# A gated MLP with split fp32 weights on eight cores: heads of the extra weights, tails of x, four PSUM banks for turned rows and an earlier LayerNorm

**Trace summary.** One profiled execution on the slowest core, in us unless ns is written; L12 is line 12 of the kernel. 1 busy time (PEld: TensorE's weight loads), 2 busy tenths in 40 slices (PEclk: granted clock), 3 DMA queues, 4 the chain that ended last, 5 costly groups with the idle time before them and its releaser, 6 DMA issues. The chain is left out here.

```text
span 959.3 us, 10466 instructions; the slowest of 8 cores (936.6 to 959.3 us)
## 1 busy us (share of the span) xinstructions
PE 812.3 (85%) x3420; PEld 449.5 (47%) x3420; DVE 722.1 (75%) x914; ACT 478.0 (50%) x774; POOL 599.7 (63%) x461
## 2 busy tenths in 40 slices
PE   3389889899889766977989869979798898989998
PEld 2343334334332222423444328867576786655455
DVE  6379989999799979997999981774655552667674
ACT  4554775665564553664777743433334221334352
POOL 3048778999889867887999973333333480255163
PEclk9758767979765555956999989989999998989799
DMA  7431734345163461330702009723432359336001
GB/s 222 103 84 44 176 85 91 100 121 141 45 142 111 84 169 44 84 82 22 164 23 67 34 11 280 203 67 108 123 110 66 110 168 241 75 77 165 2 2 44
DMA packets 69782, 98.10 MB, mean 102 GB/s; under 512 B 7008, under 2 KB 29792, under 8 KB 69728
## 3 DMA queue, kind: packets, MB, share of 16 engines
q1 hardware_dynamic: 69728, 97.44, 38.2%
HBM read 68.51 MB, written 25.17 MB: 98 GB/s over the span
## 5 line engine op out<-in xcount | busy, mean ns | idle before, releaser
L479 POOL TENSOR_TENSOR s_hc<-s_h,s_C_in 128x512 f32<-128x512 f32 x256 | 328.1, 1305 | 94.3 <-DVE s_h L808 82.5
L671 ACT ACTIVATE s_dt_ps<-s_dt_ps,s_negA 128x512 f32<-128x512 f32 x256 | 167.7, 660 | 135.4 <-PE s_dt_ps L967 133.9
L983 PE MATMUL s_dtx_ps<-s_both_in,s_spread 64*128 64x512 f32 x256 | 142.9, 591 | 58.3 <-DVE s_dtxB L791 40.4
L791 DVE TENSOR_TENSOR s_dtxB<-s_dtx_ps,s_B_in 128x512 f32<-128x512 f32 x224 | 150.4, 671 | 33.4 <-PE s_dtx_ps L983 30.2
L967 PE MATMUL s_dt_ps<-s_both_in,s_spread 64*128 64x512 f32 x256 | 158.3, 618 | 20.4 <-DVE s_h L808 20.3
L808 DVE TENSOR_TENSOR_SCAN s_h<-s_dt_ps,s_carry,s_dtxB 128x512 f32<-128x512 f32 x128 | 161.0, 1270 | 9.7 <-issue 9.7
L808 DVE TENSOR_TENSOR_SCAN s_h<-s_dt_ps,s_dtxB 128x512 f32<-128x512 f32 x128 | 155.3, 1213 | 5.5 <-DVE s_dtxB L791 5.3
L983 PEld LDWEIGHTS s_dtx_ps<-s_both_in,s_spread 64*128 64x128 f32 x256 | 53.9, 228 | 153.5 <-DVE s_dtxB L791 92.1
L1362 POOL TENSOR_TENSOR s_w_tail<-s_raw,s_w_head 128x1536 fp32r<-128x1536 f32 x14 | 51.1, 3649 | 100.6 <-ACT s_w_head L1258 100.6
L991 PE MATMUL s_y_ps<-s_hc,s_gather 128*32 128x512 f32 x512 | 95.5, 829 | 2.9 <-POOL s_hc L479 2.9
L967 PEld LDWEIGHTS s_dt_ps<-s_both_in,s_spread 64*128 64x128 f32 x256 | 57.6, 225 | 80.1 <-DVE s_h L808 70.9
(11 more groups left out here) (340 smaller groups left out, 1543.4 us busy)
## 6 DMA issues: line engine op xcount, KB each, us to landing
s_C_in<-C_s SPq DMA_DIRECT2D x32, 256.0 KB, 7.9
both_s<-s_parts SPq DMA_DIRECT2D x28, 256.0 KB, 3.0
s_both_in<-both_s SPq DMA_DIRECT2D x28, 256.0 KB, 6.5
s_k_stack<-k_s SPq DMA_DIRECT2D x12, 512.0 KB, 8.3
k_s<-s_kq_out SPq DMA_DIRECT2D x8, 512.0 KB, 3.2
s_raw<-gate_w SPq DMA_DIRECT2D x14, 256.0 KB, 4.1
s_raw<-up_w SPq DMA_DIRECT2D x14, 256.0 KB, 4.7
s_raw<-down_w SPq DMA_DIRECT2D x14, 256.0 KB, 5.0
```

The lines of the kernel that those rows point to most:

```text
L479: nc.gpsimd.tensor_tensor(hc[:, w % 8], h[:, w % 8], C_in[:, it % 2, v % 4], ALU.mult).then_inc(multiplied, 1)
L671: nc.scalar.activation(decay(w), decay(w), ACT.Exp, scale=negA[:, i:i + 1]).then_inc(exp_done, 1)
L791: nc.vector.tensor_tensor(dtxB[:, w % BRING], dtx_ps[:, POSITION[w] % 2], B_in[:, it % 2], ALU.mult).then_inc(b_done, 1)
L983: nc.tensor.matmul(dtx_ps[:, n % 2], spread[64:P, q], both_in[64:P, u, r, :], start=True, stop=True).then_inc(dtx_ready, 1)
```

**Timings so far.**

| | us |
|---|---|
| median of 3 runs | 965.32 |
| lowest, highest | 956.72, 966.80 |
| the profiled execution | 961.06 |
| its span, slowest core (core 3) | 959.3 |
| spans of the 8 cores | 936.6 to 959.3 |
| busy on core 3: PE, DVE, POOL, ACT | 812.3, 722.1, 599.7, 478.0 |
| granted TensorE clock, mean by core | 0.834 to 0.859 |

**Task.**

```python
x = x + attn_ref(layernorm(x), ...)      # Mamba, then h + mlp, see below
x = x + ffn_ref(layernorm(x), ...)       # causal attention with 16 heads of 32

def _forward(hidden_states, ...):        # the first block
    h = hidden_states + _mamba(_rmsnorm(hidden_states, norm1_w), ...)
    xn = _rmsnorm(h, norm2_w)            # 1024 rows x 512
    mlp = silu(xn @ gate_w.T) * (xn @ up_w.T) @ down_w.T   # 1408 hidden channels
    return h + mlp

def _L0_ffn_ref(x, Wa, Wp, w_std, w_rec):       # how the second block's weights are made
    s_std, s_rec = sqrt(clip(w_std, 1e-8)), sqrt(clip(w_rec, 1e-8))
    # columns of Wa for q and k scaled per head; the last 8 of each head's 32
    # channels are swapped between q and k where w_rec > 0.1; v is left as it is
```

**Change tried.**

- The split of an extra's head on ScalarE moves from the end of its set's turn to the next set's turn, behind that set's silu.
- At the change of halves VectorE does the four tails of x first, and then the sum of the first half's rows (`first_rows`) and the scale `q_sr`, which were ahead of them.
- The turned rows 2 and 3 of x go to the two banks of `gu_ps` in place of the two banks of `row_ps` again, and wait for the silu and the product of the last set of the first half. The product `down` of set 10 comes behind all four turns instead of behind the first two.
- The LayerNorm of the first half's rows (statistics, square root, scaling) moves from f = 7 to f = 6 of the second half, ahead of that turn's extra on VectorE and ahead of the next set's split on ScalarE.

```diff
-    NEXT_F, TURN_F = 7, (8, 9)
+    NEXT_F, TURN_F = 6, (8, 9)
...
+        turn_bank = lambda s: row_ps[:, s, :] if s < 2 else gu_ps[:, s - 2, :]
...   # ScalarE; head_x and VectorE's tail_x read turn_bank(s) in place of row_ps[:, s % 2, :]
                             nc.scalar.activation(gu, gu_ps[:, 0, :], ACT.Silu).then_inc(sg_done, 1)
+                            if ("extra", n - NF - 2) in ITEMS:
+                                split_extra(n - NF - 2)
                             act.wait_ge(gu_done, m + 1)
...
+                        if t == UP - 1 and f == NEXT_F:
+                            act.wait_ge(next_norm, 3)
+                            nc.scalar.activation(std[:, :], msq[:, :], ACT.Sqrt).then_inc(next_norm, 1)
                         if HIDDEN + 1 < n + 2 < SETS:
                             split_set(n + 2)
-                        if ("extra", n - NF - 1) in ITEMS:
-                            split_extra(n - NF - 1)
                         if t == UP - 1:
-                            if f == NEXT_F:
-                                act.wait_ge(next_norm, 3)
-                                nc.scalar.activation(std[:, :], msq[:, :], ACT.Sqrt).then_inc(next_norm, 1)
...   # VectorE
                         tail_x(s)
                     if t:
+                        first_rows()
                         dve.wait_ge(down_done, NF * t)
                         dve.wait_ge(xh_done, 2)
                         nc.vector.tensor_tensor(X[t - 1][:, :, :], X[t - 1][:, :, :], acc_ps[:, :, :], ALU.add).then_inc(x1_done, 1)
+                        dve.wait_ge(s_ready, 2)
+                        nc.vector.tensor_scalar(q_sr[:, :, :], s_sr[:, :, :], float(HD) ** -0.5, None, ALU.mult).then_inc(s_ready, 1)
...
+                        if t == UP - 1 and f == NEXT_F:
+                            next_layer_norm()
                         if ("extra", n - NF - 1) in ITEMS:
                             if EXTRAS[n - NF - 1][0] == "qk":
                                 mix_qk(EXTRAS[n - NF - 1][1])
                             tail_extra(n - NF - 1)
                         if t == UP - 1:
-                            if f == NEXT_F:
-                                next_layer_norm()
...
-                            if f == NF - 1:
-                                first_rows()
-                                dve.wait_ge(s_ready, 2)
-                                nc.vector.tensor_scalar(q_sr[:, :, :], s_sr[:, :, :], float(HD) ** -0.5, None, ALU.mult).then_inc(s_ready, 1)
...   # TensorE
                 def turn(s):
                     pe.wait_ge(hn_done, s + 1)
                     if s >= 2:
-                        pe.wait_ge(x_tail_done, s - 1)
+                        pe.wait_ge((sg_done, gu_done)[s - 2], NF - HIDDEN)
                     else:
                         pe.wait_ge(h_done, NS + s - 1)
                     for c in range(NC):
-                        last = nc.tensor.transpose(row_ps[:, s % 2, P * c:P * (c + 1)], H[:, s, P * c:P * (c + 1)], ident[:, :])
+                        last = nc.tensor.transpose(turn_bank(s)[:, P * c:P * (c + 1)], H[:, s, P * c:P * (c + 1)], ident[:, :])
...
                         turn(s)
-                        if s == 1:
+                        if s == NS - 1:
                             down(NF - 1)
```

More of the change, by code:

```diff
@@ L1298, in head_x @@
                     act.wait_ge(up_ready, NF - HIDDEN)
-                    nc.scalar.activation(x_head[:, :, cols], row_ps[:, s % 2, :].rearrange("p (c t) -> p c t", c=NC),
+                    nc.scalar.activation(x_head[:, :, cols], turn_bank(s).rearrange("p (c t) -> p c t", c=NC),
                                          ACT.Copy).then_inc(x_head_done, 1)
@@ L1416, in tail_x @@
                     cols = slice(P * s, P * (s + 1))
-                    nc.vector.tensor_tensor(x_tail[:, :, cols], row_ps[:, s % 2, :].rearrange("p (c t) -> p c t", c=NC),
+                    nc.vector.tensor_tensor(x_tail[:, :, cols], turn_bank(s).rearrange("p (c t) -> p c t", c=NC),
                                             x_head[:, :, cols].bitcast(F32), ALU.subtract).then_inc(x_tail_done, 1)
```

**Forecast.** In the MLP's second half the two raw slots' serial rounds, not TensorE throughout, were taken to set the pace. Terms 7.8 + 2.1 + 0.5 = 10.4 us, from 965.3 to about 955; predicted 955.5 us, range 949 to 962.

**Effect.** Change in run time: -0.96%.

The kernel is faster by 1.0%: 949.59 us against 958.82 us for the kernel before (15 runs each), ratio 0.9904 with a 95% interval of 0.9886 to 0.9922, that is 7.5 to 10.9 us. The forecast was 955.5 us from a median of 965.32, a ratio of 0.9898. That median came from 3 runs; 15 runs put the kernel before 6.5 us lower, so the forecast time is 5.9 us too long, though the forecast difference (9.8 us) is near the measured one (9.2 us).

The account below looks back on a forecast made before the run.

Parts of the forecast that it names:

- The gap at the change of halves: TensorE around the gate at the change of halves: 5.3 us of waiting and 2.5 us of lowered clock saved.
- The pace of the sets: MLP's second half: serial rounds of the two raw slots keep sets 11.47 us apart; moved heads shorten neither round.
- First wrong term: Extras' heads behind the next silu in the MLP's second half: gate products start earlier, gaining 0 to 1 us.
- Second wrong term: Norm one set earlier, late in the half: about 2.5 us saved, less 0.4 for a later head of set 19.
- The way to the other side: Earlier norm pushes two late set rounds 4 us each and lower clock returns elsewhere: 969 us; slower given 0.04.

**Why the prediction was right, and where two of its terms were wrong.**

**The main cause.** The change makes the kernel 1.0% faster (958.8 to 949.6 us) because x's tails no longer stand behind the row sums and the scale on VectorE when TensorE needs them at the change of halves. With the tails put back behind those two operations, and all the rest as changed, the kernel took 0.9986 of the time before, against 0.9904: 6.6 of the 7.8 us won up to the head of set 14 were lost again. With only the change at the halves (order on VectorE, banks, place of the down product), the section from the silu of set 10 to the last sum of the MLP took 117.7 us against 126.4 before (means over cores, one profiled execution of each kernel); with the moved heads and the earlier norm as well it took 119.2. So the gain is that of the change of halves, and the other two parts gave none by these timelines.

**The gap at the change of halves was sized right.** The prediction took 5.3 us of waiting and 2.5 us of slow clock from the rows, 7.8 together. Over the eight cores the gate of set 11 starts 5.35 us earlier after the silu of set 10, and the head of set 14, which waits for a down product behind that gate, comes 7.82 us earlier. The difference of 2.5 us between the two is mostly the clock: on core 3 the gate's 12 matmuls went from 5.25 us at a granted clock of 0.50 (1.2 GHz), behind waits of 3.17 and 1.46 us, to 2.80 us at 1.00 (2.4 GHz); over the eight cores the mean went from 5.11 to 2.83 us. The prediction didn't part the banks from the order. With two banks alone put back, the head of set 14 came 1.84 us later and core 3's clock stayed full, and of these only 0.6 us were left at the end of the section; with the late tails alone put back, it came 6.6 us later with the clock at 0.50 again on core 3, and 5.1 us were left.

**Why the tails' place mattered so much.** The scale of 32 elements took 3.42 us ahead of the tails and takes 0.17 us now, after GpSimd's tail of set 12 has ended. Before, the two ended within 0.03 us of each other (638.41 and 638.38 us). The row sums took 2.28 us more ahead of it; no run parts the two operations. The tails of x, which read PSUM, took 1.28 us a pair beside that same GpSimd operation. The Trainium skill, "SBUF — State Buffer", section "Who interferes with whom", says that VectorE and GpSimd share one pair of ports, that the one that starts first holds it for its whole instruction, and that a VectorE instruction with at most one SBUF input outside the two-port modes doesn't contend; the trace agrees, with 0.17 against 3.42 us for the scale and 1.28 us for the tails.

**The pace of the sets was read right.** The prediction held that the moved heads of the extras shorten neither slot's round (load, mix, head, tail, next load). From the head of set 15 to that of set 18 it took 34.42 us before and 34.41 after, and 34.4 with the heads put back.

**First wrong term: the moved heads, given a gain of 0 to 1 us, cost 1.4 to 2.0 by these timelines.** With the norm at its old place, the section from the silu of set 10 to the last sum takes 119.1 us with the heads moved and 117.7 without; with the earlier norm it takes 119.2 and 117.1. The kernel's time doesn't show this cost: the ratios are 0.9943 and 0.9931 in the first pair, 0.9904 and 0.9944 in the second, with intervals that overlap. Most of the cost is one step: the head of set 15 comes 12.7 us behind that of set 14, against 11.5 before, as it waits for its down weights, which land 5.7 to 7.4 us after their issue in place of 4.2 to 5.6. A 1 MB store is issued 0.5 us behind that load. With the store issued a round earlier the step was 11.6 us, and with the heads put back and the store left it was 11.5. So either of the two undone took most of the loss away. Its size varies: with the heads moved and the store behind the load, and only the banks or only the tails' place put back, the step was 12.1 and 11.8 us. The Trainium skill, "DMA: Bandwidth & Descriptors", section "Issuing engines are not separate DMA queues", says that all transfers run on the same 16 engines and interleave; the store that landed in 8.4 us beside the load and in 4.3 alone agrees. Why the moved heads make the load slower, though the set's first load is issued at the same distance from the head of set 14 (5.1 to 5.2 us before and after), stays open.

**Second wrong term: the earlier norm, given 2.1 us, is worth 0 to 0.6.** The prediction took 2.5 us from a wait of 3.06 us for the scaled rows, less 0.4 for a later head of set 19. It named the next condition of the gate behind that wait, the tail of set 20's weights, but didn't place it in time: before, that tail ended at 731.52 us and the gate started at 732.73, so only 1.2 us were to be had. From the head of set 20 to the last sum the gain of the norm is 1.1 us (26.5 and 25.4 us with the heads put back). Against that, the square root now waits 2.46 us on ScalarE right ahead of set 19's head, and the two steps before set 20 grew by 0.5 us in the same pair of runs. On core 3 before, a lower clock showed too: behind the wait of 3.06 us the granted clock was 0.68 over the next 5.3 us, and it took 28.0 us from the head of set 20 to the last sum, where five other cores took 26.5 to 26.6 (on core 0 the wait was 1.97 us and the clock 1.00).

**The sum.** The section won 7.3 us where the terms summed to 10.4: 7.8 was won up to set 14, as forecast, and the other two terms gave nothing where 2.6 us were put. The medians differ by 9.2 us, with an interval of 7.5 to 10.9. That the total lies near the forecast is thus partly chance: about 2 us of it lie outside the section and weren't traced to the change. They aren't in the mean core: the mean span of the eight cores in the two profiled executions differs by 6.4 us, and over 15 runs after and 18 of the kernel before the median of that mean is 942.0 and 948.8 us, 6.8 us apart. The time is that of the slowest core. That the time itself, 949.6 us, lies 5.9 us under the forecast comes from the start, 965.3 us, which was 6.5 us too high. The way to the other side, the late sets pushed by the norm by more than all gains, showed its direction (0.8 us lost in the steps to sets 19 and 20) and no more.

**What to carry to other kernels.**

Where an engine at a turning point has short work that another waits for and longer work that nobody waits for, put the first ahead; here a VectorE operation of 0.2 us held the queue for 3.4 us beside GpSimd, so its place counted and not its size. Before counting a wait as gain, find when the second condition of the work behind it is met (here the weights' tail, which ended 1.2 us before the gate started) and take only the distance to it. In this ring of buffers, whose rounds set the pace, moving one step earlier within a round gave nothing, while starting the ring earlier was kept: 7.8 us at set 14 were 8.7 at the end with the change of halves alone. A mark near the change is still not the end: the 1.8 us that four banks won at set 14 were 0.6 at the end of the section.

**What the runs showed of the hardware that was not expected.**

- A load of 256 KB with a 1 MB store issued 0.5 us behind it landed in 5.7 to 7.4 us in the kernel after and in 4.2 to 5.6 us in the kernel before. The store itself took 7.8 to 9.8 us after, and 4.2 to 4.3 us where it was issued a round earlier.
- After a wait of 1.62 us TensorE kept a granted clock of 1.00 on core 3; after 4.65 us, and after 3.17 and 1.46 us with 8 short transposes between, the next 12 matmuls ran at 0.50 there and took 5.25 us in place of 2.8. Over the cores of the two kernels they took 4.3 to 5.3 us.
- GpSimd's tail of a set, 3.5 us in most sets, took 4.78 us when VectorE's sum of two SBUF tensors had started 0.8 us ahead of it, and the small scale behind that sum then ended with it.
